# An eight-core Flamingo block with routed experts: order of VectorE's work between routing and experts

## The diff under test

Four things are moved, and no arithmetic is changed.

1. GpSimd works the last tile's `rstd` (`route_rstd(31)`) between the one-hots of tiles 26 and 27 instead of after both.
2. The count of blocks by expert (`nbi`, `nbs`, `nbf`, `ends2`) stands between the slot operations of the last group, and the sum `ends` between the one-hots of tiles 30 and 31.
3. `passed`, the first step of the blocks' expert numbers, stands ahead of the wait for TensorE's product with `take` instead of behind `order`.
4. The rows of the second layer (`base_y` to `slot_i`) and its gates (`den` to `pg`) stand in blocks 8 to 13 of the expert stage, each time after the block's other work on VectorE, instead of ahead of block 0.

`mark` adds an increment of a semaphore to an instruction and returns its count, `wait` waits for such a count, and `link` does both at once.

```diff
--- before.py
+++ after.py
@@ -144,6 +144,7 @@
 
 
 IN_STEPS = max(c for step in range(TILES - 1) for c in tables_at(step)) + 1
+Y_AT = 8
 LOGITS, TAKE, ORDER, EXPERT, YSLOTS = 1, 2, 3, 4, 5
 
 
@@ -701,7 +702,8 @@
                 if l == 0:
                     for t in sends_at(TILES):
                         send(t)
-                    route_rstd(TILES - 1)
+                        if t == sends_at(TILES)[0]:
+                            route_rstd(TILES - 1)
                     for t in sends_at(TILES + 2):
                         send(t)
                     gather()
@@ -1837,24 +1839,33 @@
 
                     nc.vector.tensor_tensor(dl[:], top[:, :, 1], top[:, :, 0], ALU.subtract).then_inc(s["routed"], 1)
                     read_ranks(NGROUPS - 1)
-                    slots(NGROUPS - 1)
-                    last_t0, last_n = ROUTE_GROUPS[NGROUPS - 1]
+                    counted = carry[:, virtual(NGROUPS), :]
+                    whole = [P, VIRTUAL, EXPERTS]
+                    last = NGROUPS - 1
+                    last_t0, last_n = ROUTE_GROUPS[last]
+                    slot_weigh(last)
+                    counts = route.mark(nc.vector.tensor_scalar(nbi[:], counted, float(P - 1), None, ALU.add))
+                    slot_sum(last)
+                    route.wait(counts)
+                    counts = route.mark(nc.vector.tensor_scalar(nbs[:], nbi[:], 7, None, ALU.logical_shift_right))
+                    slot_cast(last)
+                    nc.vector.tensor_tensor(reach[:], carry[:], offs[:], ALU.subtract)
+                    route.wait(counts)
+                    slot_split(last)
+                    counts = route.mark(nc.vector.tensor_copy(nbf[:], nbs[:]))
+                    slot_rows(last)
+                    route.wait(counts)
+                    counts = route.mark(nc.vector.tensor_tensor(ends2[:], nbf[:, None, :].to_broadcast([P, EXPERTS, EXPERTS]), upto,
+                                                                ALU.mult))
                     dve.wait_ge(s["ones_set"], 2)
                     dve.wait_ge(s["slots_ready"], NGROUPS)
                     dve.wait_ge(s["tab_done"], group_of(last_t0 + last_n - 1 - NHOT) + 1)
-                    for t in range(last_t0, last_t0 + last_n):
-                        last = hot(nc.vector, t)
-                    last.then_inc(s["hot_late"], 1)
-
-                    counted = carry[:, virtual(NGROUPS), :]
-                    whole = [P, VIRTUAL, EXPERTS]
-                    dve.wait_ge(s["offs_ready"], NGROUPS)
-                    route.link(nc.vector.tensor_scalar(nbi[:], counted, float(P - 1), None, ALU.add))
-                    route.link(nc.vector.tensor_scalar(nbs[:], nbi[:], 7, None, ALU.logical_shift_right))
-                    nc.vector.tensor_tensor(reach[:], carry[:], offs[:], ALU.subtract)
-                    route.link(nc.vector.tensor_copy(nbf[:], nbs[:]))
-                    route.link(nc.vector.tensor_tensor(ends2[:], nbf[:, None, :].to_broadcast([P, EXPERTS, EXPERTS]), upto, ALU.mult))
-                    route.link(nc.vector.tensor_reduce(ends[:], ends2[:], AX.X, ALU.add))
+                    hot(nc.vector, last_t0)
+                    route.wait(counts)
+                    counts = route.mark(nc.vector.tensor_reduce(ends[:], ends2[:], AX.X, ALU.add))
+                    hot(nc.vector, last_t0 + 1).then_inc(s["hot_late"], 1)
+
+                    route.wait(counts)
                     route.link(nc.vector.tensor_tensor(base[:], ends[:], nbf[:], ALU.subtract))
                     route.link(nc.vector.scalar_tensor_tensor(out=base[:], in0=base[:], scalar=float(P), in1=first_slot,
                                                               op0=ALU.mult, op1=ALU.add))
@@ -1864,34 +1875,53 @@
                     route.link(nc.vector.tensor_reduce(begin[:], mine[:], AX.X, ALU.add))
                     nc.vector.tensor_tensor(take[:], parts["blocks"][:, None, :].to_broadcast([P, 5, BCOLS]),
                                             begin[:, :, None].to_broadcast([P, 5, BCOLS]), ALU.is_equal).then_inc(s["routed"], 1)
+                    counts = route.mark(nc.vector.tensor_tensor(passed[:], iota[0:1, 0:BCOLS, None].to_broadcast([1, BCOLS, EXPERTS]),
+                                                                ends[0:1, None, :].to_broadcast([1, BCOLS, EXPERTS]), ALU.is_ge))
                     dve.wait_ge(s["tab_done"], NGROUPS + 2)
                     nc.vector.tensor_scalar(order[:], ORDER_PS, float(ID_SHIFT), None, ALU.add).then_inc(s["routed"], 1)
 
-                    route.link(nc.vector.tensor_tensor(passed[:], iota[0:1, 0:BCOLS, None].to_broadcast([1, BCOLS, EXPERTS]),
-                                                       ends[0:1, None, :].to_broadcast([1, BCOLS, EXPERTS]), ALU.is_ge))
+                    route.wait(counts)
                     route.link(nc.vector.tensor_reduce(ebf[:], passed[:], AX.X, ALU.add))
                     nc.vector.tensor_scalar(eb[:], ebf[:], float(EXPERTS - 1), None, ALU.min).then_inc(s["routed"], 1)
 
-                    route.link(nc.vector.tensor_tensor(base_y[:], reach[:], first_slot[:, None, :].to_broadcast(whole), ALU.subtract))
-                    for c in range(2):
+                    y_shift = top[:].rearrange("p t e -> p (t e)")[:, 0:2 * TILES]
+
+                    def y_weigh(c):
+
+                        if c == 0:
+                            route.link(nc.vector.tensor_tensor(base_y[:], reach[:], first_slot[:, None, :].to_broadcast(whole),
+                                                               ALU.subtract))
                         nc.vector.tensor_tensor(slots2[:, c, 0:6 * CT, :].rearrange("p (g t) e -> p g t e", t=CT),
                                                 oh[:, c, 0:6 * CT, :].rearrange("p (g t) e -> p g t e", t=CT),
                                                 base_y[:, 0:6, None, :].to_broadcast([P, 6, CT, EXPERTS]), ALU.mult)
-                    for c in range(6, NGROUPS):
-                        ts, n = group_tiles(c)
-                        shifted = nc.vector.tensor_tensor(slots2[:, :, ts, :], oh[:, :, ts, :],
-                                                          base_y[:, virtual(c), None, None, :].to_broadcast([P, 2, n, EXPERTS]), ALU.mult)
-                    route.link(shifted)
-                    y_shift = top[:].rearrange("p t e -> p (t e)")[:, 0:2 * TILES]
-                    dve.wait_ge(s["el_ready"], 1)
-                    route.link(nc.vector.tensor_reduce(y_shift, slots2.rearrange("p c t e -> p (c t) e"), AX.X, ALU.add))
-                    nc.vector.tensor_tensor(slot_i[:], slot[:].rearrange("p c t -> p (c t)"), y_shift, ALU.add)\
-                        .then_inc(s["routed"], 1)
-
-                    route.link(nc.vector.tensor_scalar(den[:], el[:], 1.0, None, ALU.add))
-                    route.link(nc.vector.reciprocal(pr[:, 0, :], den[:]))
-                    route.link(nc.vector.tensor_tensor(pr[:, 1, :], el[:], pr[:, 0, :], ALU.mult))
-                    nc.vector.tensor_scalar(pg[:], pr[:], tg[:, 2:3], None, ALU.mult)
+
+                    def y_weigh_late():
+
+                        for c in range(6, NGROUPS):
+                            ts, n = group_tiles(c)
+                            shifted = nc.vector.tensor_tensor(slots2[:, :, ts, :], oh[:, :, ts, :],
+                                                              base_y[:, virtual(c), None, None, :].to_broadcast([P, 2, n, EXPERTS]),
+                                                              ALU.mult)
+                        return route.mark(shifted)
+
+                    def y_slots(weighed):
+
+                        dve.wait_ge(s["el_ready"], 1)
+                        route.wait(weighed)
+                        return route.mark(nc.vector.tensor_reduce(y_shift, slots2.rearrange("p c t e -> p (c t) e"), AX.X, ALU.add))
+
+                    def y_rows_of(summed):
+
+                        route.wait(summed)
+                        nc.vector.tensor_tensor(slot_i[:], slot[:].rearrange("p c t -> p (c t)"), y_shift, ALU.add)\
+                            .then_inc(s["routed"], 1)
+
+                    def combine_gates():
+
+                        route.link(nc.vector.tensor_scalar(den[:], el[:], 1.0, None, ALU.add))
+                        route.link(nc.vector.reciprocal(pr[:, 0, :], den[:]))
+                        route.link(nc.vector.tensor_tensor(pr[:, 1, :], el[:], pr[:, 0, :], ALU.mult))
+                        nc.vector.tensor_scalar(pg[:], pr[:], tg[:, 2:3], None, ALU.mult)
 
                     def w1_copy(b):
 
@@ -1927,6 +1957,18 @@
                             w1_copy(b + 2)
                         if b > 0:
                             y_evac(b - 1)
+                        if b == Y_AT:
+                            y_weigh(0)
+                        elif b == Y_AT + 1:
+                            y_weigh(1)
+                        elif b == Y_AT + 2:
```

(7 more changed lines are left out.)

## The program it belongs to

```python
x = x + tanh(g_xattn[0]) * L0_xattn(layernorm(x), ctx, ctx, ...)
x = x + tanh(g_ffn[0])   * L0_ffn(layernorm(x), W_router, b_router, W1, b1, W2, b2)
x = x + tanh(g_xattn[1]) * L1_xattn(layernorm(x), ctx, ...)
x = x + tanh(g_ffn[1])   * L1_ffn(layernorm(x), w_q, bn_gamma, bn_beta, keys, down, up)

def L0_ffn(x, W_router, b_router, W1, b1, W2, b2):      # x: 4096 x 128
    logits = x @ W_router + b_router                     # 4096 x 8
    top_vals, top_idx = top_k(logits, 2)
    weights = softmax(logits where among the top two, else -inf)
    out = 0
    for e in range(8):                                   # W1[e]: 128 x 512, W2[e]: 512 x 128
        y = relu(x @ W1[e] + b1[e]) @ W2[e] + b2[e]
        out = out + y * weights[:, e]
    return out
```

## Where the time went without the edit

| | before |
|---|---|
| time, median of 3 runs | 707.62 us (707.31 to 740.57) |
| the profiled execution: time, span | 709.25 us, 707.4 us |
| spans of the 8 cores | 703.8 to 707.4 us |
| mean granted TensorE clock of the 8 cores | 0.925 to 0.93 |
| PE busy | 624.9 us (88%) |
| VectorE (DVE) busy | 550.2 us (78%) |
| ScalarE (ACT) busy | 435.7 us (62%) |
| GpSimd (POOL) busy | 413.9 us (59%) |

### Its profile

The page is one execution under the profiler, slowest core; times in us unless marked ns, Lnnn a source line. Parts: engine busy times, 40 slices in busy tenths (PEclk is TensorE's granted clock), DMA queues, the critical chain, the costliest instruction groups (busy, mean ns, idle before and its releaser), DMA issues.

```text
span 707.4 us, 20892 instructions; the slowest of 8 cores (703.8 to 707.4 us)
## 1 busy us (share of the span) xinstructions
PE 624.9 (88%) x6432; PEld 551.7 (78%) x6432; DVE 550.2 (78%) x2111; ACT 435.7 (62%) x1133; POOL 413.9 (59%) x723
## 2 busy tenths in 40 slices
PE   5999999999995399999997499999999999991557
PEld 3888888888884299999996388888888888670456
DVE  3689999899897766666664588898888988469995
ACT  3888888888883144444442288888787878331421
POOL 5334677777788545555550757788788863320714
PEclk9999999999997599999999699999999999996566
DMA  4213122120000022232224212222111110000000
GB/s 89 57 35 95 53 91 74 47 68 24 23 17 16 23 62 69 69 75 70 72 70 39 56 45 76 67 73 76 31 35 30 31 30 5 1 1 0 2 1 16
DMA packets 36095, 32.08 MB, mean 45 GB/s; under 512 B 6944, under 2 KB 29987, under 8 KB 35987
## 3 DMA queue, kind: packets, MB, share of 16 engines
q1 hardware_dynamic: 30672, 21.12, 10.7%
q0 software_dynamic: 4320, 8.86, 5.7%
q10 hardware_dynamic: 995, 0.77, 0.4%
HBM read 23.70 MB, written 7.01 MB: 43 GB/s over the span
## 4 chain that ended last, share of the span: by engine, by line
PE 48%; DVE 12%; issue 3%; DMA 2%; ACT 1%; another core or an unknown queue 1%; POOL 0%; DVEq 0%; ACTq 0%; POOLq 0%
PE S L1021 9%; PE S L1263 9%; PE B L1274 9%; PE B L1060 4%; PE PT L1038 4%; DVE U L2114 2%; DVE i L2001 2%; DMA Xg<-x_rows,order 1%; PE B L1076 1%; PE B L1054 1%; PE PT L1252 1%; PE B L1011 1%; PE B L1001 1%; PE S L1163 1%; PE B L1002 1%
## 5 line engine op out<-in xcount | busy, mean ns | idle before, releaser
L1021 PE MATMUL S<-Kbd,G 128*128 128x308 f32 x512 | 162.4, 441 | 2.8 <-ACT G L778 2.8
L778 ACT ACTIVATE G<-B,bq 32x128 f32<-32x128 f32 x256 | 92.0, 359 | 56.2 <-PE B L1011 51.5
L648 POOL DMA_INDIRECT Xg<-x_rows,order x71 | 72.2, 1017 | 66.0 <-PE PT L1252 59.1
L1519 DVE TENSOR_TENSOR E<-S,mx 128x512 f32<-128x512 f32 (+1 forms) x256 | 108.4, 465 | 0.4
L1021 PEld LDWEIGHTS S<-Kbd,G 128*128 128x128 f32 x512 | 88.2, 192 | 23.9 <-issue 3.5
L1508 DVE TENSOR_REDUCE mx<-S 128x8 f32<-128x616 f32 x128 | 100.0, 781 | 8.7 <-PE S L1021 7.9
L808 ACT ACTIVATE PTs<-PT 128x512 f32<-128x512 f32 (+1 forms) x192 | 93.8, 522 | 6.2 <-PE PT L1038 3.9
L786 ACT ACTIVATE E<-E 128x616 f32<-128x616 f32 x128 | 91.8, 717 | 6.3 <-DVE E L1519 3.3
L619 POOL DMA_INDIRECT YG<-y_rows,slot_i x64 | 63.2, 987 | 31.2 <-DMA y_rows<-ysb 16.5
L1060 PE MATMUL B<-Vbd,PTs 128*64 128x18 f32 x2048 | 79.7, 211 | 0.4 <-ACT PTs L808 0.4
L1038 PE MATMUL PT<-ident,E 128*128 128x128 f32 x512 | 78.0, 274 | 1.4 <-issue 1.1
(11 more groups left out here) (265 smaller groups left out, 1320.9 us busy)
## 6 DMA issues: line engine op xcount, KB each, us to landing
y_rows<-ysb SPq DMA_DIRECT2D x71, 64.0 KB
w<-in_w SPq DMA_DIRECT2D x16, 256.0 KB, 3.3
ctxT<-in_ctxT SPq DMA_DIRECT2D x64, 58.0 KB, 2.1
X<-in_x SPq DMA_DIRECT2D x8, 256.0 KB, 3.1
x_rows<-shared SPq DMA_DIRECT2D x32, 64.0 KB, 1.9
Xg<-x_rows,order POOLq DMA_INDIRECT x71
YG<-y_rows,slot_i POOLq DMA_INDIRECT x64
wqp<-in_wqp SPq DMA_DIRECT2D x4, 256.0 KB
```

The source lines that it names most:

```text
L648: nc.gpsimd.indirect_dma_start(out=Xg[b % NX][:], out_offset=None, in_=x_rows, in_offset=bass.IndirectOffsetOnAxis(ap=order[:, b:b + 1], a ...
L778: cp = nc.scalar.activation(QZ[tile.par][rows, q, :], B6[rows, 0:P], ACT.Identity, bias=bq[l][rows, 0:1])
L1021: mm = nc.tensor.matmul(SB[b][:, q % 2, 0:QH * LK], QZ[tile.par][:, q, :], Kbd[tile.par][:].rearrange("p h k -> p (h k)"), start=True, sto ...
L1519: sub = nc.vector.tensor_tensor(e, sc[:, :, :, k0:k1], mq[:, :, :, None].to_broadcast([P, 2, QH, k1 - k0]), ALU.subtract)
```

## Measured

The edit hardly moved the run time (-0.42%).

| | before | after |
|---|---|---|
| time, median | 707.60 us (6 runs) | 704.38 us (6 runs) |
| ratio of the times, 95% interval | | 0.9958 [0.9947, 0.9969] |
| the profiled execution: time, span | 709.25, 707.4 us | 704.45, 702.6 us |
| median of the eight cores' spans | 705.7 us | 702.0 us |

The kernel is 3.2 us faster (the interval is 2.2 to 3.8 us). The profiled executions differ by 4.8 us, which is more than the change is worth: in the execution of before the slowest core also took about 2.7 us longer than the other cores behind the expert stage.

What follows compares the result with a forecast made beforehand. Before the expert stage, a chain through VectorE and GpSimd's gathers starves TensorE, which then sets the pace, about 1.9 us a block. 1.3 + 0.8 + 1.2 = 3.3 us earlier gives 704.3 us, range 702.8 to 706.3 us.

Steps and rivals of the forecast that it cites:

- The last rstd: Before the expert stage: VectorE idled 2.19 us for the last tile's rstd; bringing it 2.1 us earlier was counted as 1.3 us.
- The block count: From first count operation to `base`, 1.3 us: placed in waits of dependent operations it still costs its issue, gaining 0.8 us.
- `passed` ahead of `order`: Before `order`: `passed` fills 0.75 us of idle time there and delays the gather by 0.1 us at most.
- The weight copy behind the rows: At block 0: with `base_y` onwards gone from ahead of the first weight copy, the gather sets the start, giving 1.2 us.
- The moved operations: In the expert stage: under 0.9 us in any block, met by idle time and TensorE's later need, so priced at nothing.
- The slow first blocks move with the start: At the expert stage's head: the slow first two blocks stay, but move with the start.
- The fear that the moved work would hold TensorE up: Strongest way to slower: the moved 3.4 us delays activations, TensorE pauses, its clock drops for some two blocks, making 711 us.

## Afterwards

### Why the prediction was right, and which of its steps were not

**The main cause.** The change made the kernel 3.2 us faster, 707.6 to 704.4 us (ratio 0.9958, 0.9947 to 0.9969), because TensorE begins the 71 expert blocks 4.34 us sooner after the last attention tile: 18.43 us behind the last residual instead of 22.77, as medians of eight cores. The stage's end came 3.77 us sooner, and what is behind it took as long as before (318.5 and 318.3 us). Each part put alone into the kernel before moved that start, the last tile's `rstd` by 1.75 us, the block count between the slot operations by 1.06, and the rows and gates taken out of the way by 1.74, of which 1.30 are its own; alone they took the time to 0.9978, 0.9982 and 0.9991 of before, which multiply to 0.9951. The last two intervals reach past 1, so that for these two the earlier start is shown by the trace, and that they shorten the time by themselves is not shown.

The prediction said 704.3 us, from 1.3 + 0.8 + 1.2 = 3.3 us. The sum met the time within 0.1 us, but by luck, since two errors cancel: the start moved by 1 us more than was forecast, and a part of it was given back where the prediction had put nothing.

- *The last rstd, 1.3 us.* Measured 1.55 us from the last residual to `dl` (8.81 to 7.26), 1.58 with this part alone. The idle time was 2.2 us, and the normalisation came 2.18 us sooner, as forecast. The prediction took off 0.8 us because the table of tile 27 would then stand ahead of the last logits on TensorE. That reason was wrong: the table stood ahead of them before too (logits 0.86 us behind the turn of the tile, 0.92 after). What kept the gain was the turn itself, which started 1.40 us behind the normalisation instead of 0.90, as medians, each time 0.25 us behind the end of `carry_u`. The counts that `carry_u` reads had been done on TensorE 1.5 us before the normalisation, and were now done 0.7 us behind its start. So the size was nearly right by a wait that the prediction had wrong.
- *The block count, 0.8 us.* This term was mis-sized. `dl` to `base` fell by 1.21 us, from 4.87 to 3.66. With the count alone moved it fell by 1.09 us, so that about 0.1 of the 1.21 came with the earlier rstd. From `nbi` to `base` it had been 1.32 us in a row, and the prediction took off 0.5 us for its issue between the slot operations. That issue cost about 0.2 us: the slot chain consists of operations of 0.2 us that wait for one another, and `nbi` starts 0.11 us behind the start of one that takes 0.19 us and that it doesn't depend on. The Trainium skill, VectorE: DVE Perf Modes, section The DRAIN you can't avoid, has the next operation start when the pipe behind the one ahead is empty, and adds that "A next op that is not held starts earlier", where a held one is one that starts only when every earlier one has finished. The trace agrees with the second by these 0.11 us.
- *`passed` ahead of `order`, at most 0.1 us lost.* Right. `base` to `order` stayed at 2.63 us.
- *The weight copy behind the rows, 1.2 us.* Right in kind, too small. The gather took over, as forecast, but the time from `order` to block 0 fell by 1.61 us, from 6.47 to 4.86. The prediction let the second turn run its 0.47 us before the first products; they start 0.27 us behind the turn's start. The second gathered block also comes a little sooner behind `order`, 4.6 us instead of 4.8.
- *The moved operations, under 0.9 us in any block, cost nothing inside the expert stage.* Wrong in one block, right in five. The four gate operations take 1.07 us (270.80 to 271.87), and took 1.08 us in the trace of before as well (243.10 to 244.18), so that "under 0.9 us" was misread. Together they delay an activation from its usual place until it starts at 271.83 us, and TensorE loses 0.21 us, on all eight cores. With the gates spread over two blocks no core had the long block, and blocks 13 to 66 took 100.48 us again instead of 100.69. That the activation's own products still began on time (272.82 us, 0.38 us after the activation ended) shows that the reserve of about 1 us was not used up by it directly. Which wait of TensorE passes the delay on to the next block is not shown by the trace and was not tried.
- *The slow first blocks move with the start.* This is the step that failed. The granted clock fell to 0.50 (1.2 GHz) within about 1 us of the last residual on seven of eight cores, before and after, and 6.9 us ahead of it on the eighth. It came back to 1.00 (2.4 GHz) 27.4 us behind the last residual before, and 23.9 us behind it after: 3.5 us earlier where the start came 4.3 us earlier. The low clock at the head of the stage lasted 5.53 us instead of 4.68. Eight products take 1.92 us at the low clock and 1.06 us at the full one, so 0.85 us more of it is about 0.4 us lost. Over the 34 of 48 cores, in six traces, whose second block is not held up by a late activation (told at the end), the first three blocks took 5.22 us and 0.41 us more for each us of low clock, with a spread of about 0.1 us (a straight line laid through them). On four cores of the whole change that activation was late, and there the first three blocks took 7.8 to 8.4 us, where they took 7.5 us on three others; the median rose by 0.54 us in all, from 7.13 to 7.67. An activation more than 3.4 us behind the block's first product was seen on 12 of 24 cores with the rows and gates moved and on none of 24 without, and these 12 cores lie 0.2 to 1.6 us above the line, 0.9 as the median. So it seems to come with the moved work, though that work itself stands only in blocks 8 to 13; this is a second cost that the prediction put at nothing, and its cause is open. With the 0.21 us of the long block this makes block 66 start 3.53 us earlier and not 4.34. That the stage's end moved by 3.77 us is the spread of the last five blocks.

That the clock's return is an account of its own is shown by the parts alone. With the count alone it stayed at 27.4 us behind the residual although the start moved by 1.06 us, and the stage ended only 0.48 us earlier. With the rstd alone it came 2.9 us earlier for a start that moved by 1.75, and the stage ended 2.19 us earlier. Half of the start's move plus half of the return's move gives 0.5 and 2.3 us for these two, and 3.9 less 0.2 for the whole change, where 0.48, 2.19 and 3.77 were measured. It gives too much where activations were late on four cores: 2.3 against 2.03 us with only the rows and gates moved, and 4.0 against 3.29 with the whole change and the gates in two blocks. The Trainium skill says of the clock, in TensorE: Matmul & The Clock Gate, section What's actually happening, that "the default state is throttled, and activity releases the throttle". The trace agrees: on all 48 cores of the six traces the return came only after block 0 had begun, 2.7 to 6.2 us behind its start.

The fear that the moved work would hold TensorE up long enough for the clock to fall was not borne out: the clock stayed at 1.00 through blocks 8 to 15 on every core.

From the stage's 3.77 us to the time's 3.2 there are 0.2 us more in the stages behind it (318.3 to 318.5 us), and the rest lies within the interval (2.2 to 3.8 us): the time is that of the slowest core of eight, and the cores' stages differ by up to 4 us in one execution.

### What to carry to other kernels

Where one engine's chain of short dependent operations keeps TensorE waiting, put independent short operations into its waits: six of them, 1.3 us in a row, cost about 0.2 us here. Take out of the chain whatever is read only a stage later, but spread it by the slack of each block and not by convenient units: a 1 us lump cost 0.2 us where pieces of up to 0.7 us cost nothing in their blocks. When TensorE starts at its low clock, price an earlier start by the start and by the clock's return, each for about half (0.41 us was lost for each us of low clock here), and expect the second to differ from core to core and from run to run.

### What was not expected of the hardware

- The clock came back between 2.7 and 6.2 us after block 0 began, over 48 cores in six traces, for nearly the same work. Two cores of one execution can lie 3 us apart in it, so a change of 1 us here is hard to see in the time: with the block count alone moved, over 12 runs, the interval of the ratio was 0.57% wide, 4 us.
- On some cores the second block's activation on VectorE starts late. On the core shown above, after the change:

```profile
246.94 0.61 DVE L1937 TENSOR_SCALAR HT<-S,b1T 128x128 f32<-128x128 f32 x2 [2.69 <-remote]
...
247.80 1.15 PE L1276 MATMUL B<-w,HT 128*128 x8 [0.84 <-DVE HT L1937]
```

  It starts 4.2 us behind that block's first product (242.74 us), where it is 1.6 to 2.7 us on cores that don't have this, most often 2.1, and TensorE waits 0.84 us for it. (`remote` is a releaser that the profile of this core doesn't show.) It took 3.5 to 4.3 us on four cores of the whole change, on four with the gates in two blocks and on four with only the rows late, and 3.2 and 3.4 us on two cores before. The cause stays open. The late starts, of 3.5 us and more, came only in the three traces with the rows and gates moved into the blocks, in none of the three without. Whether code loading is the cause was not tried; on this core a packet of an instruction queue took from 241.6 to 242.6 us and the next came at 250.1, and cores without the late activation had such packets inside this stretch (243.3 to 244.4 us on one), so that these packets don't tell the two apart.
- With only the last tile's rstd moved, the profiled execution took 704.95 us, 2.2 us less than the median of its 12 runs. One execution's trace shows steps well, but its total should not be read as the kernel's time.
